# Second graph convolution multiplies by its weights at the source

## The chip, the core and the metric

The kernel runs on one core of one Trainium2 chip. The metric is the device time of one execution in microseconds (us). All data are 32-bit floats. The engines are TensorE (PE; PEld is its loading of weights), VectorE (DVE), ScalarE (ACT), GpSimd (POOL) and SyncE (SP), which work on instruction streams of their own and tell each other by semaphores. SyncE issues plain transfers (DMA), GpSimd issues gathers and scatters by a list of indices.

## The reference

There are 100,000 nodes with 128 features (x) and 50,000 edges (src, dst) sorted by dst. Four layers follow each other, each ending in a layer norm of x plus the layer: a graph attention, a dense attention along edges, a two-step graph convolution (GCN), and a tensor-product layer on edges. The change is in the third, which is

```python
def _gcn_norm(edge_index, num_nodes):
    loop = jnp.arange(num_nodes)
    src = concatenate([edge_index[0], loop]); dst = concatenate([edge_index[1], loop])
    deg = segment_sum(ones_like(dst), dst, num_nodes)
    dinv = where(deg > 0, rsqrt(deg), 0.0)
    return src, dst, dinv[dst] * dinv[src]

def _gcn_layer(x, src, dst, norm, W, b, num_nodes):
    h = x @ W
    return segment_sum(h[src] * norm[:, None], dst, num_nodes) + b

x1 = relu(_gcn_layer(x,  src, dst, norm, W0, b0, N))
x2 = relu(_gcn_layer(x1, src, dst, norm, W1, b1, N))
x  = _layernorm(x + x2)
```

Each node also has an edge to itself. A node to which no edge leads has the degree 1, so for it a layer is a plain x W + b, and both layers follow from its own row alone.

## The kernel before

**Two kinds of row.** The kernel sorts the 100,000 nodes by whether an edge leads to them. There is a row per edge ("edge rows", of which the last of each destination holds that node's result; lastB marks it), and a row for every node computed as if it had no edges ("default rows"). A table in DRAM has both; an index picks the one that is valid. The stages run one after the other: prepare, scores_and_sort, gat_softmax (1345 to 3310 us of the profile), gat_sums with the attention's first layer (to 3820), attention_scores (to 4530), attention_softmax with its second layer (to 4932), gcn_first (to 5518), gcn_second (to 6128), final_edges (to 7444). Names in the profile are stage and tile: gsm_ is gat_softmax; both GCN stages print as gs_ in the profile, and are gs0_ and gs1_ in the lists of instructions.

**gat_softmax (from L943)** does two things at once. GpSimd gathers 392 x 128 scores (98 items of four gathers, L987) and, after a softmax over them on VectorE, scatters the results (L994). Beside that the other engines compute all default rows to their end: 196 items (HALVES) of 512 nodes. Of an item TensorE turns x into a transposed layout (tp, L1135), multiplies by w0 with the features on the partitions (zp, L1141), ScalarE applies bias b0 and relu (zT, L1045). Of zT TensorE makes two things: it turns it back (zr, L1147), which ScalarE copies (L1050) and SyncE stores as z, the row that gcn_second gathers; and it puts the bias b1 into hp by a product of a row of ones with b1 (L1150) and adds zT w1 (L1152). VectorE computes y = relu(hp) + x (L1090) and measures it (L1309 to L1323), ScalarE takes the root (sd, L1055 and L1057), VectorE makes the scale and offset (rs, nb, L1342 to L1101), ScalarE applies them (o, L1352), SyncE stores o. The first 100 slots (SPLIT) run ahead of the softmax and the rest after it.

**Order.** `pipeline` gives each engine a list of parts with a lag each: in slot s the engine does part f for item s - lag, in the order of the list. TensorE has (second, 2), (first, 1), (turn, 0); ScalarE apply 4, root 3, copy_z 2, relu 1, copy 0; VectorE scale 3, add 2; SyncE load_x 0, store_z 3, store_o 5. After the first 16 slots four slots are the body of a hardware loop. A tile has four or two buffers, and `wait_item(engine, sem, t, u, back)` waits until the item that many before has passed.

**gcn_first (from L1746)** has 98 items of 512 edge rows. GpSimd gathers the source rows (xs, L1768), SyncE loads the node's own row (own). TensorE turns both into one accumulation (tp, L194 and L195: `accumulate_turned`, 8 passes), VectorE scans along the edges of a destination (sc, L1820), TensorE multiplies by w0 with the edges on the partitions (hp, L1799), VectorE multiplies by dinv and adds b0 (L1827, four operations, one for each 128 edges), ScalarE applies relu and a second dinv with the mark of the last edge (dlastB, L1809, four), SyncE stores the row z. **gcn_second** (L1837) does the same with z: turning, scan, then the product by w1 (L1909) on top of b1 over the root of the degree (L1906), and then relu, x and the norm.

A 32-bit product stands in the records as two passes over TensorE, a turning as one. An item of gat_softmax has 20 passes (4 + 2 + 8 + 2 + 4), of gcn_first 16, of gcn_second 18.

## Time and profile before

| | us |
|---|---|
| runs, median (lowest to highest) | 7444.68 (7438.64 to 7454.59) |
| the profiled execution | 7446.39 |
| its span | 7444.3 |
| TensorE busy | 3669.2 (49%) |
| VectorE busy | 3558.8 (48%) |
| ScalarE busy | 2634.9 (35%) |
| GpSimd busy | 3724.6 (50%) |
| mean granted clock of TensorE | 0.699 of full speed |

The engines' shares are means over nine stages that have different limits. A line with "[0.50 <-PE ...]" says that the engine was idle 0.50 us before the instruction, and what it was waiting for; "remote" or a DMA name that has nothing to do with the instruction means that the releaser was not recognized, and "issue" that the engine waited for nothing that the profile shows. A row of a group by form ends in the idle time of the whole group before its instructions.

### The profile page before, as it was taken

The numbers are of one execution on the slowest core, as the hardware profiler recorded it, in microseconds if no ns is written. First come the engines' busy times: TensorE is split into PE (matmuls) and PEld (weight loads), VectorE is DVE, ScalarE is ACT, GpSimd is POOL, SyncE is SP. The second block draws the span as 40 slices with busy tenths as digits, with TensorE's granted clock in tenths as the row PEclk, the third lists the DMA queues.
The fourth block names the chain that finished last, engine by engine and source line by source line (L and its number), as shares of the span: only waits on it lengthen the run. The fifth ranks groups of instructions, "written<-read, shape, count | busy, mean of one in ns | idle before, by whom it ended". The sixth has DMA issues, their size and how long they took to land. (4 is left out here: it accounts for less than half of the span.)

```text
span 7444.3 us, 83670 instructions
## 1 busy us (share of the span) xinstructions
PE 3669.2 (49%) x18822; PEld 2953.8 (40%) x18822; DVE 3558.8 (48%) x12705; ACT 2634.9 (35%) x6767; POOL 3724.6 (50%) x3928
## 2 busy tenths in 40 slices
PE   2444444211793114864557875545557864344444
PEld 2444343100461003543446664435545544333443
DVE  4584444200565002567851117953336665555556
ACT  0014444100682004864543333432224442222222
POOL 4656556577003773002345552346656656555555
PEclk9755555555896557986779997766667666666667
DMA  2236666211682003664456665755557763222222
GB/s 59 63 97 184 191 182 191 58 23 19 201 261 70 21 24 108 214 189 137 130 131 158 160 156 156 199 144 137 137 133 178 182 162 79 76 72 77 75 74 66
DMA packets 1287275, 925.52 MB, mean 124 GB/s; under 512 B 163260, under 2 KB 1174241, under 8 KB 1286899
## 3 DMA queue, kind: packets, MB, share of 16 engines
q1 hardware_dynamic: 1170800, 743.88, 34.9%
q0 software_dynamic: 112896, 179.36, 10.8%
q10 hardware_dynamic: 3458, 1.02, 0.1%
q14 instruction: 88, 0.72, 0.0%
q8 instruction: 33, 0.54, 0.0%
HBM read 506.86 MB, written 422.54 MB: 125 GB/s over the span
## 5 line engine op out<-in xcount | busy, mean ns | idle before, releaser
L994 POOL DMA_INDIRECT t_alpha<-gsm_raw,gsm_edge_idx x392 | 401.0, 1023 | 587.1 <-DVE gsm_raw L1126 462.7
L1147 PE MATMUL gsm_zr<-kept_ident,gsm_zT 128*128 128x128 f32 x784 | 141.3, 307 | 923.5 <-ACT gsm_zT L1045 702.5
L1998 POOL DMA_INDIRECT out_dram<-mss_o,kept_scat_idx x392 | 390.5, 996 | 407.3 <-ACT mss_o L1352 279.0
L514 POOL DMA_INDIRECT sort_xd<-in_x_dram,kept_dst_idx x392 | 377.9, 964 | 376.3 <-DMA t_xdst<-sort_xd 195.5
L744 PE MATMUL sort_sps<-kept_wa,sort_xdT 128*128 128x4 f32 x784 | 222.3, 354 | 601.0 <-ACT sort_xsT L768 561.8
L1472 POOL DMA_INDIRECT asc_xs<-t_t,kept_idx_a x392 | 369.8, 943 | 296.2 <-issue 121.6
L1865 POOL DMA_INDIRECT gs_xs<-t_z,kept_idx_a x392 | 395.4, 1009 | 199.0 <-issue 108.2
L987 POOL DMA_INDIRECT gsm_raw<-t_al,gsm_from_idx x392 | 402.0, 1025 | 162.7 <-issue 123.1
L1147 PEld LDWEIGHTS gsm_zr<-kept_ident,gsm_zT 128*128 128x128 f32 x784 | 90.0, 151 | 973.8 <-ACT gsm_zT L1045 750.1
L1768 POOL DMA_INDIRECT gs_xs<-t_t,kept_idx_b x392 | 369.7, 943 | 203.8 <-issue 103.6
L1090 DVE SCALAR_TENSOR_TENSOR gsm_y<-gsm_hp,gsm_x 128x512 f32<-128x512 f32 x196 | 135.6, 692 | 693.3 <-remote 606.3
L744 PEld LDWEIGHTS sort_sps<-kept_wa,sort_xdT 128*128 128x128 f32 x784 | 210.4, 328 | 635.0 <-ACT sort_xsT L768 572.1
L2006 POOL DMA_INDIRECT mss_xs<-t_x,kept_idx_a x392 | 378.1, 965 | 167.3 <-issue 117.0
L2090 DVE TENSOR_TENSOR_SCAN mss_sc<-kept_cont,mss_sc,mss_tp 128x512 f32<-128x512 f32 (+1 forms) x196 | 240.3, 1268 | 446.0 <-DMA t_x<-gs_o 432.9
L516 POOL DMA_INDIRECT sort_xs<-in_x_dram,kept_src_idx x392 | 377.4, 963 | 120.2 <-issue 120.2
L1045 ACT ACTIVATE gsm_zT<-gsm_zp,kept_b0col 128x512 f32<-128x512 f32 x196 | 134.6, 687 | 736.3 <-remote 526.8
L2019 PE MATMUL mss_xtp<-kept_ident,mss_xk 128*128 128x128 f32 x392 | 84.3, 354 | 618.1 <-ACT mss_xsT L2058 585.8
L1566 DVE CUSTOM_DVE_ANT_0 asc_prod<-asc_qp,asc_xs 128x128 f32<-128x128 f32 x392 | 90.6, 287 | 539.7 <-remote 246.6
L2058 ACT COPY mss_xsT<-mss_xtp 128x512 f32<-128x512 f32 x98 | 57.4, 586 | 815.2 <-remote 696.9
L1352 ACT ACTIVATE gsm_o<-gsm_y,gsm_nb,gsm_rs 128x128 f32<-128x128 f32 x784 | 323.4, 489 | 16.3 <-issue 16.0
L1352 ACT ACTIVATE sort_o<-sort_x,sort_nb,sort_rs 128x128 f32<-128x128 f32 x792 | 312.2, 487 | 0.0
L1391 POOL TENSOR_TENSOR l_xb<-l_x,kept_bias 128x512 f32<-128x512 f32 x98 | 129.0, 1318 | 365.6 <-DMA l_x<-t_xdst 364.9
(530 smaller groups left out, 12378.0 us busy)
## 6 DMA issues: line engine op xcount, KB each, us to landing
t_t<-sort_o SPq DMA_DIRECT2D x66, 792.0 KB
t_x<-gsm_o SPq DMA_DIRECT2D x196, 264.0 KB
sort_x<-in_x_dram SPq DMA_DIRECT2D x66, 768.0 KB
gsm_x<-t_t SPq DMA_DIRECT2D x196, 256.0 KB
t_z<-gsm_z SPq DMA_DIRECT2D x196, 256.0 KB
out_dram<-gsm_o SPq DMA_DIRECT2D x196, 256.0 KB
t_t<-l_o SPq DMA_DIRECT2D x98, 264.0 KB
t_t<-ats_o SPq DMA_DIRECT2D x98, 264.0 KB
```

The lines of the kernel that those rows point to most:

```text
L514: pool.indirect_dma_start(xd[u][:, j, :], None, A["x"], bass.IndirectOffsetOnAxis(K["dst_idx"][:, c:c + 1], 0)).then_inc(gathered[u], 16)
L516: pool.indirect_dma_start(xs[u][:, j, :], None, A["x"], bass.IndirectOffsetOnAxis(K["src_idx"][:, c:c + 1], 0)).then_inc(gathered[u], 16)
L744: pe.matmul(sps[:, j, 0:HEADS], xdT[u % 2][:, j, :], K["wa"][:, HEADS:8], start=True, stop=False)
L987: pool.indirect_dma_start(raw[:, c, 0:HEADS], None, T["al"], bass.IndirectOffsetOnAxis(from_idx[:, c:c + 1], 0)).then_inc(gathered[u], 16)
L994: pool.indirect_dma_start(T["alpha"], bass.IndirectOffsetOnAxis(edge_idx[:, c:c + 1], 0), raw[:, c, :], None).then_inc(scattered[u], 16)
L1352: ac = act.activation(norm["o"][u][:, g, :], norm["y"][u][:, g, :], ACT.Identity, bias=norm["nb"][u][:, g:g + 1], scale=norm["rs"][u][:, g ...
L1472: pool.indirect_dma_start(xs[u][:, j, :], None, T["t12"][0:EP + N], bass.IndirectOffsetOnAxis(K["idx_a"][:, c:c + 1], 0)).then_inc(gathere ...
L1768: pool.indirect_dma_start(xs[u][:, j, :], None, T["t12"], bass.IndirectOffsetOnAxis(K["idx_b"][:, c:c + 1], 0)).then_inc(gathered[u], 16)
L1865: pool.indirect_dma_start(xs[u][:, j, :], None, T["z1"], bass.IndirectOffsetOnAxis(K["idx_a"][:, c:c + 1], 0)).then_inc(gathered[u], 16)
L1998: pool.indirect_dma_start(T["out"], bass.IndirectOffsetOnAxis(K["scat_idx"][:, c:c + 1], 0), o[u][:, j, :], None, bounds_check=N - 1, oob_ ...
L2006: pool.indirect_dma_start(xs[u][:, j, :], None, T["x3"], bass.IndirectOffsetOnAxis(K["idx_a"][:, c:c + 1], 0)).then_inc(gathered[u], 16)
L2090: sn = dve.tensor_tensor_scan(sc[u][:, a, :], goes_on(K, t, u), tp[:, a].rearrange("p j i -> p (j i)"), sc[(u - 1) % BUFS][:, a, 4 * P - 1 ...
```

## The change

The row z that is stored and gathered for the second convolution is now z w1. The product with w1 is linear and the sum over the edges comes after it, so it can be made before the gather.

- **Default rows (gat_softmax).** hp = zT w1 without bias. ScalarE copies z from hp (`copy_z`, lag 3). VectorE makes bp = hp + b1 (a new operation and a new PSUM tile), waiting also for ScalarE's copy, and y = relu(bp) + x. The turning back (zr) and the bias product are gone: 14 passes instead of 20. zT has four buffers instead of two, zp two instead of one. All lags behind the product go up by one: second 3, add 3, scale 4, copy_z 3, root 4, apply 5, store_z 4, store_o 6.
- **gcn_first.** `lift` multiplies by w0 with the features on the partitions (one product of 512 columns, 2 passes). VectorE adds b0 times the root of the degree in one operation over 512 columns; the roots come as a line that SyncE loads, broadcast to 128 partitions (`load_line`). ScalarE's relu is one operation, TensorE multiplies by w1 (`multiply`, 8 passes, lag 5), and ScalarE scales out of PSUM (four Copy with dlast2B = dinv2 x last). 18 passes instead of 16. The store's lag is 9 instead of 7.
- **gcn_second.** The four products by w1 become four turnings (product with the identity, one pass each), in the same accumulation on top of b1: 14 passes instead of 18.
- **gat_sums** computes dlast2B once.

```diff
-        zT = [sb(f"zT{v}", [P, 4, P]) for v in range(2)]
+        zT = [sb(f"zT{u}", [P, 4, P]) for u in range(BUFS)]
-        zp, zr = ps("zp", [P, 4 * P]), ps("zr", [P, 4, D])
+        zp = [ps(f"zp{v}", [P, 4 * P]) for v in range(2)]
+        bp = ps("bp", [P, 4, D])
...
             def copy_z(t, u):
-                act.wait_ge(z_turned[u], t + 1)
+                act.wait_ge(multiplied[u], t + 1)
                 wait_item(act, z_stored, t, u, 4, 16)
-                act.copy(z[u][:], zr[:]).then_inc(z_copied[u], 1)
+                act.copy(z[u][:], hp[u % 2][:]).then_inc(z_copied[u], 1)
...
-            parts = [(apply, 4, HALVES), (root, 3, HALVES), (copy_z, 2, HALVES), (relu, 1, HALVES), (copy, 0, HALVES)]
+            parts = [(apply, 5, HALVES), (root, 4, HALVES), (copy_z, 3, HALVES), (relu, 1, HALVES), (copy, 0, HALVES)]
...
             def add(t, u):
                 dve.wait_ge(multiplied[u], t + 1)
+                if not is_item(t, u, 0):
+                    wait_item(dve, x_used, t, u, 1)
+                dve.wait_ge(z_copied[u], t + 1)
+                dve.tensor_tensor(bp[:], hp[u % 2][:], K["b1"][:].unsqueeze(1).broadcast_to([P, 4, D]), ALU.add).then_inc(biased[u], 1)
+                dve.wait_ge(biased[u], t + 1)
                 wait_item(dve, norm["normed"], t, u, 4)
-                dve.scalar_tensor_tensor(out=y[u][:], in0=hp[u % 2][:], scalar=0.0, in1=x[u][:],
+                dve.scalar_tensor_tensor(out=y[u][:], in0=bp[:], scalar=0.0, in1=x[u][:],
                                          op0=ALU.max, op1=ALU.add).then_inc(x_used[u], 1)
...
-            parts = [(scale, 3, HALVES), (add, 2, HALVES)]
+            parts = [(scale, 4, HALVES), (add, 3, HALVES)]
...
             def second(t, u):
                 pe.wait_ge(z_ready[u], t + 1)
-                wait_item(pe, z_copied, t, u, 1)
-                for j in range(4):
-                    tr = pe.transpose(zr[:, j, :], zT[u % 2][:, j, :], K["ident"][:])
-                tr.then_inc(z_turned[u], 1)
-                wait_item(pe, x_used, t, u, 2)
-                pe.matmul(hp[u % 2][:], K["row0"][:], K["b1"][:].unsqueeze(1).broadcast_to([P, 4, D]), start=True, stop=False)
-                for j in range(4):
-                    mm = pe.matmul(hp[u % 2][:, j, :], zT[u % 2][:, j, :], K["w1"][:], start=False, stop=(j == 3))
+                wait_item(pe, biased, t, u, 2)
+                for j in range(4):
+                    mm = pe.matmul(hp[u % 2][:, j, :], zT[u][:, j, :], K["w1"][:], start=True, stop=True)
                 mm.then_inc(multiplied[u], 1)
-            parts = [(second, 2, HALVES), (first, 1, HALVES), (turn, 0, HALVES)]
+            parts = [(second, 3, HALVES), (first, 1, HALVES), (turn, 0, HALVES)]
...
+            def load_line(t, u):
+                wait_item(sp, taken, t, u, 4)
+                roots = T["droot"][bass.ds(4 * BUFS * t + 4 * u, 4), :].rearrange("(a c) p -> a (c p)", a=1)
+                sp.dma_start(line[u][:], roots.broadcast_to([P, 4 * P])).then_inc(line_loaded[u], 16)
...
-            pipeline(sp, (load, 0), (store, 7))
+            pipeline(sp, (load, 0), (load_line, 1), (store, 9))
...
-            def multiply(t, u):
+            def lift(t, u):
                 pe.wait_ge(scanned[u], t + 1)
                 wait_item(pe, taken, t, u, 2)
-                for j in range(4):
-                    mm = pe.matmul(hp[u % 2][:, j, :], sc[u][:, j * P:(j + 1) * P], K["w0"][:], start=True, stop=True)
+                pe.matmul(zp[u % 2][:], K["w0"][:], sc[u][:], start=True, stop=True).then_inc(lifted[u], 1)
+
+            def multiply(t, u):
+                pe.wait_ge(z_ready[u], t + 1)
+                wait_item(pe, ready, t, u, 2)
+                for j in range(4):
+                    mm = pe.matmul(hp[u % 2][:, j, :], zT[u][:, j * P:(j + 1) * P], K["w1"][:], start=True, stop=True)
                 mm.then_inc(multiplied[u], 1)
-            pipeline(pe, (multiply, 2), (turn, 0))
+            pipeline(pe, (multiply, 5), (lift, 2), (turn, 0))
...
             def activate(t, u):
                 act.wait_ge(taken[u], t + 1)
+                wait_item(act, multiplied, t, u, 4)
+                act.activation(zT[u][:], y[u][:], ACT.Relu).then_inc(z_ready[u], 1)
+
+            def scale(t, u):
+                act.wait_ge(multiplied[u], t + 1)
                 wait_item(act, stored, t, u, 4, 16)
                 for j in range(4):
-                    ac = act.activation(o[u][:, j, :], y[u][:, j, :], ACT.Relu, scale=K["dlastB"][:, bass.ds(4 * BUFS * t + 4 * u + j, 1)])
+                    ac = act.activation(o[u][:, j, :], hp[u % 2][:, j, :], ACT.Copy, scale=K["dlast2B"][:, bass.ds(4 * BUFS * t + 4 * u + j, 1)])
                 ac.then_inc(ready[u], 1)
-            pipeline(act, (activate, 4))
+            pipeline(act, (scale, 6), (activate, 4))
...
             def take(t, u):
-                dve.wait_ge(multiplied[u], t + 1)
-                wait_item(dve, ready, t, u, 4)
-                for j in range(4):
-                    st = dve.scalar_tensor_tensor(out=y[u][:, j, :], in0=hp[u % 2][:, j, :],
-                                                  scalar=K["dinvB"][:, bass.ds(4 * BUFS * t + 4 * u + j, 1)], in1=K["b0"][:],
-                                                  op0=ALU.mult, op1=ALU.add)
-                st.then_inc(taken[u], 1)
+                dve.wait_ge(lifted[u], t + 1)
+                dve.wait_ge(line_loaded[u], 16 * t + 16)
+                wait_item(dve, z_ready, t, u, 4)
+                dve.scalar_tensor_tensor(out=y[u][:], in0=line[u][:], scalar=K["b0col"][:, 0:1], in1=zp[u % 2][:],
+                                         op0=ALU.mult, op1=ALU.add).then_inc(taken[u], 1)
...
-                    mm = pe.matmul(hp[u % 2][:, j, :], sc[u][:, j * P:(j + 1) * P], K["w1"][:], start=False, stop=(j == 3))
+                    mm = pe.matmul(hp[u % 2][:, j, :], lhsT=sc[u][:, j * P:(j + 1) * P], rhs=K["ident"][:], start=False, stop=(j == 3), is_transpose=True)
```

The instructions of TensorE in gat_softmax before, from one slot's w1 product (hp1) to the next's; the number in a name is the buffer:

```order
L1152 MATMUL gsm_hp1<-kept_w1,gsm_zT1 128x128 x4
L1141 MATMUL gsm_zp<-gsm_xT0,kept_w0 128x512
L1135 MATMUL gsm_tp1<-kept_ident,gsm_x1 128x128 x4
L1147 MATMUL gsm_zr<-kept_ident,gsm_zT0 128x128 x4
L1150 MATMUL gsm_hp0<-kept_b1,kept_row0 128x512
L1152 MATMUL gsm_hp0<-kept_w1,gsm_zT0 128x128 x4
```

and the changed kernel's at the same place:

```order
L1153 MATMUL gsm_hp1<-kept_w1,gsm_zT3 128x128 x4
L1147 MATMUL gsm_zp1<-gsm_xT1,kept_w0 128x512
L1141 MATMUL gsm_tp0<-kept_ident,gsm_x2 128x128 x4
L1153 MATMUL gsm_hp0<-kept_w1,gsm_zT0 128x128 x4
L1147 MATMUL gsm_zp0<-gsm_xT0,kept_w0 128x512
```

Behind one slot's turning of x the next slot's w1 product now follows at once, of the zT that is three items back instead of two.

VectorE in gat_softmax before, from the scale and offset of one item to the statistics of the next:

```order
L1342 RECIPROCAL gsm_rs1<-gsm_sd1 128x4
L1344 SCALAR_TENSOR_TENSOR gsm_nb1<-gsm_mv1,gsm_rs1 128x4
L1098 RECIPROCAL gsm_rs11<-gsm_sd11 128x4
L1101 TENSOR_TENSOR gsm_o1<-gsm_sd1,gsm_rs11 128x4
L1090 SCALAR_TENSOR_TENSOR gsm_y2<-gsm_hp0,gsm_x2 128x512
L1309 BN_STATS gsm_stats2<-gsm_y2 128x6 x4
```

and in the changed kernel:

```order
L1344 RECIPROCAL gsm_rs0<-gsm_sd0 128x4
L1346 SCALAR_TENSOR_TENSOR gsm_nb0<-gsm_mv0,gsm_rs0 128x4
L1104 RECIPROCAL gsm_rs10<-gsm_sd10 128x4
L1107 TENSOR_TENSOR gsm_o0<-gsm_sd0,gsm_rs10 128x4
L1093 TENSOR_TENSOR gsm_bp<-gsm_hp1,kept_b1 128x512
L1096 SCALAR_TENSOR_TENSOR gsm_y1<-gsm_bp,gsm_x1 128x512
L1311 BN_STATS gsm_stats1<-gsm_y1 128x6 x4
```

The addition of b1 stands between the scale of one item and the y of the next.

TensorE in gcn_first before, from the product by w0 (hp0) into the turning of the next item:

```order
L1799 MATMUL gs0_hp0<-kept_w0,gs0_sc2 128x128 x4
L194 MATMUL gs0_tp0<-kept_ident,gs0_xs0 128x128
L195 MATMUL gs0_tp0<-kept_ident,gs0_own0 128x128
L194 MATMUL gs0_tp0<-kept_ident,gs0_xs0 128x128
L195 MATMUL gs0_tp0<-kept_ident,gs0_own0 128x128
```

and in the changed kernel:

```order
L1815 MATMUL gs0_hp0<-kept_w1,gs0_zT0 128x128 x4
L1809 MATMUL gs0_zp1<-gs0_sc3,kept_w0 128x512
L194 MATMUL gs0_tp1<-kept_ident,gs0_xs1 128x128
L195 MATMUL gs0_tp1<-kept_ident,gs0_own1 128x128
L194 MATMUL gs0_tp1<-kept_ident,gs0_xs1 128x128
```

The product by w1, of an item five back, stands ahead of the product by w0 of the item two back, and both ahead of the turning.

## Rows read from the trace of the kernel before

**Rows 1.** Busy time by stretch (windows): two fast, one slow of gat_softmax; gcn_first; gcn_second.

```profile
core 0: us, PE busy (x) PEld busy (x) DVE busy (x) ACT busy (x) POOL busy (x), PEclk, DMA share, GB/s
1875.00:2265.00 390.00, 333.86 (x1776) 221.43 (x1774) 246.58 (x1247) 317.56 (x803) 1.40 (x2) 0.96 0.76 241
2340.00:2865.00 525.00, 72.38 (x205) 45.02 (x206) 32.84 (x164) 45.87 (x102) 400.54 (x392) 0.54 0.10 26
2865.00:3310.00 445.00, 345.18 (x1706) 228.34 (x1704) 238.48 (x1208) 362.65 (x822) 0.00 (x0) 0.91 0.64 204
4932.00:5518.00 586.00, 301.95 (x1568) 284.39 (x1568) 222.83 (x495) 125.05 (x392) 369.75 (x392) 0.68 0.52 133
5518.00:6128.00 610.00, 453.47 (x1764) 312.06 (x1764) 378.22 (x1377) 282.29 (x882) 396.30 (x393) 0.67 0.67 171
```

**Rows 2.** Timeline of TensorE, one slot of the slow stretch.

```profile
start us, us, engine line op out<-in xcount [idle before <-releaser]
1592.59 1.11 PE L1147 MATMUL gsm_zr<-kept_ident,gsm_zT 128*128 128x128 f32 x4 [42.23 <-issue]
...
1595.20 1.92 PE L1152 MATMUL gsm_hp<-kept_w,gsm_zT 128*128 128x128 f32 x8
1603.68 2.07 PE L1141 MATMUL gsm_zp<-gsm_xT,kept_w 128*128 128x512 f32 x2 [6.57 <-issue]
1605.55 1.06 PE L1135 MATMUL gsm_tp<-kept_ident,gsm_x 128*128 128x128 f32 x4
```

**Rows 3.** Timeline of ScalarE, the same stretch.

```profile
1557.99 0.58 ACT L1050 COPY gsm_z<-gsm_zr 128x512 f32<-128x512 f32 x1 [8.70 <-issue]
1591.84 0.69 ACT L1045 ACTIVATE gsm_zT<-gsm_zp,kept_b0col 128x512 f32<-128x512 f32 x1 [33.27 <-remote]
...
1614.24 0.58 ACT L1050 COPY gsm_z<-gsm_zr 128x512 f32<-128x512 f32 x1 [8.70 <-remote]
```

**Rows 4.** Timeline of all engines, one fast slot of gat_softmax.

```profile
2001.71 0.69 DVE L1090 SCALAR_TENSOR_TENSOR gsm_y<-gsm_hp,gsm_x 128x512 f32<-128x512 f32 x1
...
2002.14 0.69 ACT L1045 ACTIVATE gsm_zT<-gsm_zp,kept_b0col 128x512 f32<-128x512 f32 x1 [0.50 <-PE gsm_zp L1141]
...
2002.88 0.66 PE L1147 MATMUL gsm_zr<-kept_ident,gsm_zT 128*128 128x128 f32 x4 [0.34 <-ACT gsm_zT L1045]
...
2003.89 0.16 DVE L1323 TENSOR_TENSOR gsm_mv<-gsm_mv,gsm_diff 128x4 f32<-128x4 f32 x1
...
2004.74 0.29 ACT L1055 ACTIVATE gsm_sd<-gsm_mv,kept_eps 128x4 f32<-128x4 f32 x1
...
2005.12 1.02 PE L1141 MATMUL gsm_zp<-gsm_xT,kept_w 128*128 128x512 f32 x2
...
2005.15 0.18 DVE L1342 RECIPROCAL gsm_rs<-gsm_sd 128x4 f32<-128x4 f32 x1 [1.09 <-ACT gsm_sd L1055]
...
2005.86 0.69 DVE L1090 SCALAR_TENSOR_TENSOR gsm_y<-gsm_hp,gsm_x 128x512 f32<-128x512 f32 x1
...
2006.18 0.69 ACT L1045 ACTIVATE gsm_zT<-gsm_zp,kept_b0col 128x512 f32<-128x512 f32 x1 [0.50 <-PE gsm_zp L1141]
```

**Rows 5.** Groups by form: GpSimd gathers, gcn_second, then gcn_first.

```profile
L1865 POOL DMA_INDIRECT gs_xs<-t_z,kept_idx_a x392 | 395.4, 1009 | 199.0 <-issue 108.2 <-remote 53.8 <-POOLq L93 20.9
...
L1768 POOL DMA_INDIRECT gs_xs<-t_t,kept_idx_b x392 | 369.7, 943 | 203.8 <-issue 103.6 <-DMA t_t<-sort_o 68.8 <-DMA asm_rows<-t_w 22.4
```

**Rows 6.** Timeline of VectorE and TensorE, from scan to scan in gcn_first.

```profile
5209.29 1.28 DVE L1820 TENSOR_TENSOR_SCAN gs_sc<-kept_cont,gs_sc,gs_tp 128x512 f32<-128x512 f32 x1 [6.41 <-DMA asm_rows<-t_w]
...
5210.49 1.10 DVE L1827 SCALAR_TENSOR_TENSOR gs_y<-gs_hp,kept_dinvB,kept_b 128x128 f32<-128x128 f32 x4
...
5211.73 2.04 PE L1799 MATMUL gs_hp<-kept_w,gs_sc 128*128 128x128 f32 x8 [5.50 <-DVE gs_y L1827]
...
5215.77 1.28 DVE L1820 TENSOR_TENSOR_SCAN gs_sc<-kept_cont,gs_sc,gs_tp 128x512 f32<-128x512 f32 x1 [4.17 <-DMA t_t<-sort_o]
```

**Rows 7.** Groups by form: w0 in gcn_first, PSUM addition, table load.

```profile
L1799 PE MATMUL gs_hp<-kept_w,gs_sc 128*128 128x128 f32 x784 | 173.3, 393 | 264.8 <-DVE gs_y L1827 226.0 <-issue 38.7
...
L1425 DVE TENSOR_TENSOR l_y<-l_hp,kept_totB 128x512 f32<-128x512 f32 x98 | 67.8, 692 | 40.9 <-PE l_hp L1407 30.9 <-issue 7.8
...
L1352 ACT ACT_TABLE_LOAD x23 | 29.5, 1283 | 0.4
```

More of the change, by code:

```diff
@@ L1751, in gcn_first @@
         sc = [sb(f"sc{u}", [P, 4 * P]) for u in range(BUFS)]
[L1752 removed]
+        line = [sb(f"line{u}", [P, 4 * P]) for u in range(BUFS)]
+        y = [sb(f"y{u}", [P, 4 * P]) for u in range(BUFS)]
+        zT = [sb(f"zT{u}", [P, 4 * P]) for u in range(BUFS)]
         o = [sb(f"o{u}", [P, 4, D]) for u in range(BUFS)]
         tp = [ps(f"tp{v}", [P, 4, P]) for v in range(2)]
+        zp = [ps(f"zp{v}", [P, 4 * P]) for v in range(2)]
         hp = [ps(f"hp{v}", [P, 4, D]) for v in range(2)]
         gathered, own_loaded = sems("gathered"), sems("own_loaded")
[L1757 removed]
+        turned, scanned, lifted, taken = sems("turned"), sems("scanned"), sems("lifted"), sems("taken")
+        line_loaded, z_ready, multiplied = sems("line_loaded"), sems("z_ready"), sems("multiplied")
         ready, stored, zero_set = sems("ready"), sems("stored"), sem("zero_set")
```

19 lines of the change are left out of this document (9 added, 10 removed).

## The prediction, as made before the changed kernel had run

> **What bounds the kernel now.** I read the windows by stage first. No engine is over 50% busy over the whole span, so the bound differs from stage to stage, and three stages are touched: gat_softmax (1345 to 3310 us), gcn_first (4932 to 5518), gcn_second (5518 to 6128) [rows 1]. In gat_softmax the reader is to see two kinds of stretch. While GpSimd issues its 392 scatters (2340 to 2865) TensorE is 14% busy, and it is the same while GpSimd issues as many small gathers before (about 1352 to 1876); in the stretches behind either it is 86 and 78% busy [rows 1].
>
> Why the slow stretches are slow: in the timeline TensorE's work of a slot lies between 1592.59 and 1606.6 [rows 2], but its readers start much later and evenly spread. ScalarE copies zr at 1557.99, makes zT at 1591.84 and copies the next zr at 1614.24 [rows 3]. So a slot takes 56.25 us. A slot has 20 TensorE passes (4 turning z, 2 bias, 8 w1, 2 w0, 4 turning x; a 32-bit product counts two): 2.81 us each. From the zr reader to the zT reader lie bias, w1 and w0, 12 passes: 33.85 us, 2.82 each. From zT to the next zr lie 8 passes, 22.4 us, 2.80 each. TensorE's completions come out late and in order here, at a pace per pass, while GpSimd issues transfers; I do not know why, only that the pace fits both gaps.
>
> The Trainium skill ("TensorE: Matmul & The Clock Gate", "The cost: per-tile semaphore tail") has completion increments that serialize, each at 26.3 ns. By a price per increment a slot would go from 4 to 3 of them, 42.2 us, and 525 us would hold 12.4 slots where I count 13.3 below, and the gain would shrink by some 8 us; the 26.3 ns is a hundredth of what the rows show, and the two gaps above go by passes (12 to 8), not by increments (2 to 2), so the trace speaks against it.
>
> In the fast stretches a slot is 4.04 us, from zT at 2002.14 to zT at 2006.18 [rows 4]. The loop runs from ScalarE's zT to TensorE's turning of z (2002.88), bias, w1 and w0 (2005.12), and to the next zT, for which ScalarE waits 0.50 us. VectorE waits 1.09 us a slot for sd, so it has slack.
>
> In gcn_first and gcn_second GpSimd's gathers set the pace: 98 items in 586 and 610 us, 5.98 and 6.22 each. Each gather is 943 or 1009 ns, and 0.26 to 0.28 of issue (103.6 and 108.2 us over 392); beyond that GpSimd waits 68.8+22.4 = 91.2 us in one stage and 53.8+20.9 = 74.7 in the other [rows 5], for buffers that TensorE has turned. In gcn_first the way back to "turned" is seen from scan to scan: scan at 5209.29, the four scalings with dinv from 5210.49 to 5211.6, w0 at 5211.73 (TensorE idle 5.50 before it, released by VectorE's scaling), the turning, and the next scan at 5215.77 [rows 6].
>
> **gat_softmax.** Out go four turnings and the bias product, 6 of 20 passes; w1 is then read by ScalarE (as z W1) and by VectorE. A slow slot becomes 14 x 2.81 = 39.4 us, provided that the queue stays filled, which the w1 product with its lag of 3 does. 525 us hold 9.3 slots before and 13.3 after: 4.0 more in either slow stretch.
>
> Fast slots, first part: of the 2.24 us from 2002.88 to 2005.12 six of fourteen passes go, about 1 us of 4.04. In its place comes VectorE's own loop, since it now adds b1 itself: y start to the last mv 2.34 us (2001.71 to 2003.89 + 0.16), sd with two handovers 0.39, rs to y 0.71 (2005.15 to 2005.86) [rows 4], the added bias operation 0.69 as the same form with a PSUM input has in the list by form [rows 7], with its gap 0.73. That is 4.17. ScalarE's five jobs need about 3.5, so they stay below. 100 slots: before 90.7 x 4.04 = 366.4, after 86.7 x 4.17 = 361.5: -5. Second part: two table loads of 1.28 us in four slots [rows 7] put 0.64 on each slot; 101 slots, of them 91.7 fast at about 5.0. After 102 slots (one more of lag), 88.7 fast; VectorE's loop with the loads is 4.81, still under 5.0, so I take 5.05: 448 against 459, -11. The extra operation may also cost more than its cover in some slots (+2). gat_softmax: -14. Bounds: the slots won with no slot dearer -37, and rival E's slots +45.
>
> **gat_sums.** One more 128x392 operation in a linked chain: under the 0.69 of a 128x512 one, +1. (Bounds 0 and +1.)
>
> **gcn_first.** Removed per item: three of four VectorE scalings (5210.49 to about 5211.6 becomes one operation of 0.69: 0.43 off the way from scan to TensorE). The w0 product in 8 passes (1.84 us, 5211.73 to the turning) becomes one product of 2 passes on 512 columns, 2.07 as gsm_zp in the slow stretch [rows 2]: even. The w1 product (8 passes, as long again) stands at the head of TensorE's slot with lag 5, in the 5.50 us that TensorE now waits. If the way back bound every item, 98 x 0.43 = -42; no row says how often, I take half, -21. Against it: 18 passes for 16; if GpSimd's waits grow with the passes, 91.2 x 2/16 = +11. Two more slots of lag at the end, with no gathers left, about 2 us each: +4. The 98 broadcast loads (256 KB written each) go to SyncE's queue beside a 52% DMA share [rows 1]; VectorE needs the line a slot and more after its issue, cost nothing; were it late, it would be what is late next for the take. ScalarE: one relu and four scalings, under 2.3 us of 5.98. Sum -6. Bounds: -60 (most of the 91) and +75 (rival C).
>
> **gcn_second.** The w1 product of 8 passes becomes 4 turnings into the same accumulation: 18 passes to 14; at the 2.04 us that eight passes took [rows 6], some 0.23 each, TensorE loses 90 of its 453 us [rows 1]. Only GpSimd's waits can be won: between 0 and 74.7 us. In proportion to passes 74.7 x 4/18 = 17; if the way back shortens by those 4 x 0.23 us in each item, all of it. I take 30, nearer the first.
>
> **Sum**: -14 + 1 - 6 - 30 = -49. The profiled execution took 7446.4 (span 7444.3), 1.7 over the median of 7444.7; -49 gives 7397, and I say 7398.
>
> **Rivals.**
> A, more of it: all of gcn_second's waits go (-75), the way back gains in gcn_first what I halve (-27): 7446 - 14 - 75 - 27 + 1 = 7331 at the full, 7355 as its middle. For it: TensorE's idle time before w0 is 226 us by VectorE's scaling in gcn_first [rows 7]. Against: GpSimd's waits are short stretches that late completions cause, not only the way.
> B, the chain moves but the pace stays: completions in both gcn stages are held back until GpSimd pauses, so a shorter queue wins nothing there: -14 + 1 + 4 + 11 - 5: 7443. For it: the late completions of gat_softmax under the same kind of work of GpSimd [rows 2, 3]; against: the turning that began near 5213.6 was read at 5215.77, promptly [rows 6].
> C, slower: gcn_first's w1 product stands ahead of the turning in TensorE's in-order queue and waits for z_ready and for the scaled output two items back. If ScalarE, itself waiting for late completions of the product, is late, then turning, "turned" and GpSimd wait behind it, and an item scales with its passes: 5.98 x 18/16 = +0.75, x 98 = +73; with gcn_second at -17, gat_softmax -14: 7446 + 73 + 4 - 17 - 14 = 7492. It decides from where ScalarE's answer takes more than a slot of 6 us over the lag; the slot's spare now is 5.5 us, so against it.
> D, slow stretches do not follow the passes (GpSimd's pace sets the slot whatever is in it): the 4 + 4 slots go, +37: 7434.
> E, slower: TensorE's clock. Granted clock is 0.96 and 0.91 in the fast stretches, 0.67 to 0.70 in gcn stages with a looser queue [rows 1]. TensorE loses 6 of 20 passes; should it fall to 1.2 GHz there, w1, w0 and turning take 1.92, 2.07 and 1.06 [rows 2], less some overlap, so slots of about 4.6 and 5.3: +37 and +22 more, 7457. The Trainium skill ("TensorE: Matmul & The Clock Gate", "Part 1: The HAM clock gate (the "warmup" mystery)") has the throttled state as the default, which activity releases; by that the removal costs clock. The trace agrees in direction (0.54 in the slow stretch [rows 1]).
>
> **How the numbers follow.** Forecast 0.40, A 0.15, B 0.15, C 0.10, D 0.10, E 0.10. What this kernel's measurement can tell from no change is about 0.2%, 15 us: 7430 to 7460. Faster: all of A, nearly all of the forecast and part of D, 0.58; same: B and half of D and E, 0.21; slower: C, rest of E and what I have not seen, 0.21. The range 7340 to 7475 leaves out C and the far end of A.
>
> **What would show it.** Slow stretch: zr is gone, and y starts 39 to 40 us apart; 56 would be D. At 2000 us slots of 4.1 to 4.2 with VectorE no longer waiting over 0.5 for sd and a granted clock above 0.9; 4.5 and a low clock would be E. GpSimd's gather rows: issue idle unchanged, waits 80 to 95 in gcn_first and 40 to 50 in gcn_second; near zero in both is A, unchanged in both is B, above 150 in gcn_first is C. I am wrong if gcn_first's waits rise by more than gcn_second's fall, or if the load of x, for which no row shows a landing time, holds the fast slots: its way is one slot shorter now.

## The result, and the profile after

The changed kernel takes 7494.45 us (median of 9 runs, 7463.45 to 7503.09) against 7446.75 for the kernel before (10 runs, 7438.64 to 7466.27): a ratio of 1.0058, 95% interval 1.0045 to 1.0072. It is 0.6% slower, where I forecast 0.6% faster, and the time lies above my range of 7340 to 7475. Its profiled span is 7491.0 us, 46.7 more than before.

Where it lies, by the first gather or scatter of each stage in the two traces (us):

| stretch | before | after | difference |
|---|---|---|---|
| gat_softmax, first gather to first scatter | 987.8 | 1014.9 | +27.2 |
| first scatter to the last y of the default rows | 963.4 | 982.3 | +18.9 |
| gcn_first, to the first gather of the next stage | 585.5 | 588.2 | +2.7 |
| gcn_second, the same | 608.6 | 602.1 | -6.5 |

These make +42.3 of the 46.7. The rest lies in the other stages, mostly in the last one, which the change does not touch; in four traces of one other chip below that stage took 1344 to 1359 us, so 4 us in a pair of traces tell nothing. So the loss is in gat_softmax, and the gains that I forecast for the GCN stages are mostly not there.

The windows of the changed kernel: the fast stretch of the first half, the slow and the fast stretch of the second half, gcn_first, gcn_second (columns as in [rows 1]):

```profile
1890.00:2288.00 398.00, 254.29 (x1164) 165.47 (x1164) 292.98 (x1261) 303.73 (x757) 0.00 (x0) 0.84 0.72 222
2367.00:2892.00 525.00, 64.25 (x208) 44.78 (x208) 55.80 (x237) 63.58 (x139) 399.48 (x391) 0.54 0.13 34
2892.00:3349.00 457.00, 264.70 (x1138) 175.79 (x1138) 287.52 (x1235) 350.01 (x785) 0.98 (x1) 0.79 0.61 189
4977.00:5565.00 588.00, 376.75 (x1764) 284.76 (x1764) 184.80 (x199) 166.82 (x490) 369.83 (x392) 0.77 0.68 176
5565.00:6168.00 603.00, 421.99 (x1372) 259.98 (x1372) 378.49 (x1379) 281.66 (x882) 397.72 (x393) 0.59 0.65 172
```

TensorE's granted clock is 0.84 and 0.79 in the fast stretches, where it was 0.96 and 0.91 [rows 1]. In the stretch of the scatters 16 y are made instead of 12, and VectorE does 55.80 us of work instead of 32.84, a part of it the added operation. In gcn_second the clock is down to 0.59.

The slow stretch, ScalarE's timeline:

```profile
1541.96 0.69 ACT L1046 ACTIVATE gsm_zT<-gsm_zp,kept_b0col 128x512 f32<-128x512 f32 x1 [6.64 <-issue]
1552.46 0.58 ACT L1041 COPY gsm_xT<-gsm_tp 128x512 f32<-128x512 f32 x1 [9.81 <-DMA t_t<-sort_o]
...
1574.15 0.59 ACT L1051 COPY gsm_z<-gsm_hp 128x512 f32<-128x512 f32 x1 [19.19 <-remote]
1581.39 0.69 ACT L1046 ACTIVATE gsm_zT<-gsm_zp,kept_b0col 128x512 f32<-128x512 f32 x1 [6.65 <-issue]
```

From zT to zT it is 39.43 us, 14 passes of 2.82 us. From zT to xT lie the 4 turnings of x (10.50 us), to the copy of z the 8 passes of w1 (21.69), from there to zT the 2 passes of w0 (7.24): less even than the whole slot, but in the order of the passes. My step on this held to 0.1%: 39.4 forecast. The first half ran 12 slow slots (9 before).

The fast slot did not hold. The changed kernel's timeline, two slots:

```profile
2063.26 0.69 DVE L1096 SCALAR_TENSOR_TENSOR gsm_y<-gsm_bp,gsm_x 128x512 f32<-128x512 f32 x1
...
2063.40 0.66 PE L1141 MATMUL gsm_tp<-kept_ident,gsm_x 128*128 128x128 f32 x4 [2.26 <-DMA gsm_x<-t_t]
...
2064.14 0.59 SPq L1014 DMA_DIRECT2D gsm_x<-t_t  x1
...
2067.68 0.66 PE L1141 MATMUL gsm_tp<-kept_ident,gsm_x 128*128 128x128 f32 x4 [0.21 <-DMA gsm_x<-t_t]
...
2068.37 0.58 ACT L1041 COPY gsm_xT<-gsm_tp 128x512 f32<-128x512 f32 x1 [0.18 <-PE gsm_tp L1141]
...
2068.85 1.65 ACT L1354 ACTIVATE gsm_o<-gsm_y,gsm_nb,gsm_rs 128x128 f32<-128x128 f32 x4
...
2070.40 0.28 ACT L1056 ACTIVATE gsm_sd<-gsm_mv,kept_eps 128x4 f32<-128x4 f32 x1
...
2070.81 0.18 DVE L1344 RECIPROCAL gsm_rs<-gsm_sd 128x4 f32<-128x4 f32 x1 [0.53 <-ACT gsm_sd L1056]
...
2071.55 0.70 DVE L1093 TENSOR_TENSOR gsm_bp<-gsm_hp,kept_b 128x512 f32<-128x512 f32 x1
2072.29 0.69 DVE L1096 SCALAR_TENSOR_TENSOR gsm_y<-gsm_bp,gsm_x 128x512 f32<-128x512 f32 x1
...
2072.36 0.66 PE L1141 MATMUL gsm_tp<-kept_ident,gsm_x 128*128 128x128 f32 x4 [2.11 <-DMA gsm_x<-t_t]
...
2073.17 0.59 SPq L1014 DMA_DIRECT2D gsm_x<-t_t  x1
```

Here is to be seen what I named and did not price, the way of the load of x. y ends at 2063.95; only then is its x free, and SyncE issues the load at 2064.14. TensorE turns the loaded x at 2067.68, 3.54 us after the issue. ScalarE copies xT at 2068.37, and since its queue is in order, only then applies (2068.85, four operations), takes the root (2070.40); VectorE scales (2070.81), adds b1 (2071.55) and makes y at 2072.29. From y to y along that way are 9.03 us, and two slots pass in them: 4.52 a slot. The turning at 2072.36 waits 2.11 us for its load, and 50 of the 82 turnings in this stretch wait over 1.5; before, no turning of the fast stretch of the first half had idle time ahead of it, as in

```profile
2001.94 0.60 PE L1135 MATMUL gsm_tp<-kept_ident,gsm_x 128*128 128x128 f32 x4
```

From the first y behind the last slow slot the median distance of y in the first half's fast stretch is 4.54 (before 4.13), the mean 4.58 over 83 slots (before 4.07 over 88); two slots together take 9.18 in the mean and never less than 8.85. Ahead of them lies one slot of 17.9 us in which the queue of the slow stretch empties; it is in none of the means.

The groups by form of the changed kernel (columns as in [rows 5]):

```profile
L1884 POOL DMA_INDIRECT gs_xs<-t_z,kept_idx_a x392 | 397.4, 1014 | 194.7 <-issue 109.7 <-remote 45.3 <-POOLq L93 20.0
...
L1774 POOL DMA_INDIRECT gs_xs<-t_t,kept_idx_b x392 | 369.8, 943 | 207.5 <-issue 106.6 <-DMA t_t<-sort_o 80.5 <-DMA asm_rows<-t_w 11.3
...
L1141 PE MATMUL gsm_tp<-kept_ident,gsm_x 128*128 128x128 f32 x784 | 162.2, 342 | 281.2 <-DMA gsm_x<-t_t 280.9
```

Against [rows 5] GpSimd's waits in gcn_first are 80.5 + 11.3 = 91.8 us (before 91.2), in gcn_second 45.3 + 20.0 = 65.3 (before 74.7); with the releasers that are not printed, all idle time but the issue is 85.0 there, before 90.8. The third row is the load's way again: 280.9 us of TensorE idle ahead of turning x, released by the load.

### The profile page after: what moved, and what is told of

The parts are those of the page before. It is cut to its first block and busy times, and to the rows that moved or that the text cites. A ratio compares the mean times of both kernels' runs of the same rounds, so it can differ in the third digit from the quotient of the medians.

```text
span 7491.0 us, 81192 instructions
## 1 busy us (share of the span) xinstructions
PE 3532.5 (47%) x17450; PEld 2785.7 (37%) x17450; DVE 3664.5 (49%) x12608; ACT 2688.3 (36%) x6865; POOL 3716.2 (50%) x3928
## 5 line engine op out<-in xcount | busy, mean ns | idle before, releaser
L1147 PE MATMUL gsm_zp<-gsm_xT,kept_w 128*128 128x512 f32 x392 | 284.9, 818 | 973.5 <-issue 830.6
L1147 PEld LDWEIGHTS gsm_zp<-gsm_xT,kept_w 128*128 128x128 f32 x392 | 80.7, 255 | 985.2 <-issue 837.4
L1093 DVE TENSOR_TENSOR gsm_bp<-gsm_hp,kept_b 128x512 f32<-128x512 f32 x196 | 137.2, 700 | 533.6 <-remote 341.6
L1344 DVE RECIPROCAL gsm_rs<-gsm_sd 128x4 f32<-128x4 f32 x196 | 34.8, 178 | 627.6 <-issue 360.8
L1841 DVE TENSOR_TENSOR_SCAN gs_sc<-kept_cont,gs_sc,gs_tp 128x512 f32<-128x512 f32 (+1 forms) x98 | 125.2, 1278 | 394.6 <-DMA t_t<-sort_o 318.3
```

The source lines that it names most:

```text
L1147: pe.matmul(zp[u % 2][:], K["w0"][:], xT[u % 2][:].rearrange("p j i -> p (j i)"), start=True, stop=True).then_inc(z_made[u], 1)
```

## The experiments

All are compared with the kernel before, run on the same chip each time; the chips differ by over 1%, so ratios are compared, and durations of stages only as said. The theories at the start: the load's way sets the fast slot (rivals: the added VectorE operation by itself; TensorE's lower clock), and GpSimd's waits in the GCN stages do not follow TensorE's passes, since completions come out when GpSimd pauses (rival: the way back that I had priced).

**Only gat_softmax changed** (gsm_only): the kernel before with the parts of the diff that touch gat_softmax.

> The kernel before with the changed gat_softmax alone; both GCN stages stay as they were (so the second convolution applies w1 twice on default rows). If the whole loss is made in gat_softmax, as the two profiles say (its two halves are 27 and some 11 to 19 us longer), this is 38 to 50 us slower than the kernel before. If the GCN stages make part of the loss, it is 20 to 35 slower only.

Measured 1.0071, interval 1.0055 to 1.0088: +53 us, above the 38 to 50 that I gave it. Its fast slots are near the changed kernel's, mean 4.56 (4.58) and median 4.46 (4.54). The whole loss is made there.

**Only the GCN stages changed** (gcn_only): the other parts of the diff.

> The kernel before with the changed gcn_first and gcn_second alone (default rows are stored without w1). Theory of the pause (completions of TensorE come out when GpSimd pauses, so GpSimd's waits do not follow the passes): -8 to +5 us against the kernel before. My forecast's theory of the way back and the passes: -36 us. GpSimd's waits in the two stages: about 90 and 65 us by the first, 85 and 45 by the second.

Measured 0.9983 (0.9972 to 0.9995), -13 us with 4 to 21 in the interval. By first gathers gcn_first took 596.0 us against 594.8 in gsm_only on the same chip, gcn_second 611.8 against 615.6: -2.6 together, beside -3.8 in the first pair of traces. The time moved a little more than the stages show; either is far from the -36 of my forecast. GpSimd's waits did not follow either: 91.0 + 9.7 = 100.7 and 66.3 + 19.6 = 85.9 us, where the stages of the kernel before have 100.7 and 79.7 in gsm_only. Here the pause theory was near, though the median lies outside the -8 to +5 that I gave it; where the other 10 us come from, no trace shows.

**The load's way relieved** (relief):

> The changed kernel with ScalarE's copy of xT one slot later (lag 1), TensorE's w0 product and ScalarE's relu at lag 2 instead of 1; no instruction more or less. Theory of the load's way: y frees x, the load of x lands 3.5 us later, turning and xT stand before the next slot's scaling; with a slot of slack that loop is gone, a fast slot goes from 4.74 (median 4.55) to VectorE's loop of 4.2 to 4.3, and the whole is 35 to 60 us faster than the changed kernel, about even with the kernel before (7435 to 7455). Rival, the added VectorE operation itself or TensorE's lower clock sets the slot: 4.6 to 4.75 still, no gain over 10 us.

```diff
-            parts = [(apply, 5, HALVES), (root, 4, HALVES), (copy_z, 3, HALVES), (relu, 1, HALVES), (copy, 0, HALVES)]
+            parts = [(apply, 5, HALVES), (root, 4, HALVES), (copy_z, 3, HALVES), (relu, 2, HALVES), (copy, 1, HALVES)]
...
-            parts = [(second, 3, HALVES), (first, 1, HALVES), (turn, 0, HALVES)]
+            parts = [(second, 3, HALVES), (first, 2, HALVES), (turn, 0, HALVES)]
```

Measured 0.9963 (0.9949 to 0.9977): 0.94% under the changed kernel's 1.0058, some 70 us, and 0.4% faster than the kernel before. No instruction was taken out. Its timeline:

```profile
2061.01 0.59 SPq L1014 DMA_DIRECT2D gsm_x<-t_t  x1
...
2063.59 0.70 DVE L1093 TENSOR_TENSOR gsm_bp<-gsm_hp,kept_b 128x512 f32<-128x512 f32 x1
2063.94 0.58 ACT L1041 COPY gsm_xT<-gsm_tp 128x512 f32<-128x512 f32 x1
2064.32 0.69 DVE L1096 SCALAR_TENSOR_TENSOR gsm_y<-gsm_bp,gsm_x 128x512 f32<-128x512 f32 x1
...
2064.58 0.66 PE L1141 MATMUL gsm_tp<-kept_ident,gsm_x 128*128 128x128 f32 x4 [1.87 <-DMA gsm_x<-t_t]
...
2067.03 0.18 DVE L1344 RECIPROCAL gsm_rs<-gsm_sd 128x4 f32<-128x4 f32 x1 [0.36 <-ACT gsm_sd L1056]
...
2067.79 0.70 DVE L1093 TENSOR_TENSOR gsm_bp<-gsm_hp,kept_b 128x512 f32<-128x512 f32 x1
...
2068.52 0.69 DVE L1096 SCALAR_TENSOR_TENSOR gsm_y<-gsm_bp,gsm_x 128x512 f32<-128x512 f32 x1
```

y at 2064.32 and 2068.52, a slot of 4.20, VectorE's own loop as forecast (4.17). The load still takes 3.57 us from issue (2061.01) to turning (2064.58, with 1.87 of idle), but ScalarE copies that xT a slot later and nothing waits. The gain is larger than I wrote because both halves win. Against gsm_only, which ran on the same chip: 83 slots at 4.26 instead of 4.56 (-25 us), and in the second half 82 at 4.76 instead of 5.23 (-39). TensorE is still idle for 268.0 us ahead of turning x, released by the load (280.9 in the changed kernel): this idle time by itself did not cost the 70 us, but what stood behind it in ScalarE's queue.

**Without the addition of b1** (no_bias):

> The changed kernel without VectorE's addition of b1 in gat_softmax (default rows lack b1). The load's way, two slots of together 9.03 us, is shorter by 0.74 us and a slot 4.15 to 4.3, 30 to 45 us faster than the changed kernel. If the added operation binds by VectorE's own loop (4.17 with it, 3.43 without), a slot falls under 4.0, 60 us faster. If TensorE's clock alone sets it, nothing changes.

```diff
-                dve.tensor_tensor(bp[:], hp[u % 2][:], K["b1"][:].unsqueeze(1).broadcast_to([P, 4, D]), ALU.add).then_inc(biased[u], 1)
-                dve.wait_ge(biased[u], t + 1)
...
-                dve.scalar_tensor_tensor(out=y[u][:], in0=bp[:], scalar=0.0, in1=x[u][:],
+                dve.scalar_tensor_tensor(out=y[u][:], in0=hp[u % 2][:], scalar=0.0, in1=x[u][:],
...
-                wait_item(pe, biased, t, u, 2)
+                wait_item(pe, x_used, t, u, 2)
```

Measured 0.9968 (0.9956 to 0.998), 0.89% under the changed kernel, some 67 us. The median slot is 4.20 (mean 4.21); the load's way shorter by 0.74 over two slots gives (9.03 - 0.74) / 2 = 4.15, VectorE's own loop would have given 3.43. The 67 us are more than the 30 to 45 of that theory and would by themselves fit the 60 of its rival; the slot decides between them. So leaving out an operation brings no more than moving a copy by a slot: the operation cost because it stood on the load's way.

**More passes in the changed kernel** (after_18):

> The changed kernel; in gat_softmax two of the four w1 products are made twice, 18 passes a slot instead of 14, none of them on the way from y through the load of x to the next y. Theory of the load's way: a fast slot stays 4.7 (mean; 4.55 median), whatever the clock does; theory of the clock: more work raises the granted clock from 0.86 towards 0.96 and the slot falls to 4.3 or less. Slow slots are a third point for the pace per pass: 18 x 2.816 = 50.7 us; by completion increments (three a slot, unchanged) they would stay 39.4. In all 20 to 30 us slower than the changed kernel, a ratio of 1.009 to 1.010.

```diff
                 wait_item(pe, biased, t, u, 2)
+                for j in range(2):
+                    pe.matmul(hp[u % 2][:, j, :], zT[u][:, j, :], K["w1"][:], start=True, stop=True)
                 for j in range(4):
```

Measured 1.0071 (1.0047 to 1.0096), so 0.13% over the changed kernel, less than I had put down. The slow slots, in VectorE's timeline, 50.68 us apart:

```profile
1589.49 0.69 DVE L1096 SCALAR_TENSOR_TENSOR gsm_y<-gsm_bp,gsm_x 128x512 f32<-128x512 f32 x1
...
1640.17 0.69 DVE L1096 SCALAR_TENSOR_TENSOR gsm_y<-gsm_bp,gsm_x 128x512 f32<-128x512 f32 x1
...
1690.86 0.69 DVE L1096 SCALAR_TENSOR_TENSOR gsm_y<-gsm_bp,gsm_x 128x512 f32<-128x512 f32 x1
```

and the fast stretch of the first half:

```profile
1916.00:2300.00 384.00, 258.71 (x1513) 184.12 (x1514) 295.43 (x1271) 302.39 (x763) 0.00 (x0) 0.95 0.74 232
```

50.68 is 18 passes of 2.816, beside 56.2 for 20 and 39.42 for 14: three points on one line through zero, with the number of completion increments unchanged between two of them. In the fast stretch four passes more raised the clock from 0.86 to 0.95 (the 0.84 of the row further up has the slot in it in which the queue empties), and the slot hardly moved. The fast stretches of all kernels, from the first y behind the last slow slot to the last y (us):

| kernel | first half, mean | median | granted clock | second half, mean |
|---|---|---|---|---|
| before | 4.07 | 4.13 | 0.99 | 4.85 |
| changed | 4.58 | 4.54 | 0.86 | 5.25 |
| gsm_only | 4.56 | 4.46 | 0.87 | 5.23 |
| relief | 4.26 | 4.20 | 0.94 | 4.76 |
| no_bias | 4.21 | 4.20 | 0.97 | 4.89 |
| after_18 | 4.54 | 4.50 | 0.95 | 5.20 |

The changed kernel's own trace says the same of the clock: of its pairs of slots the 24 that had the full clock throughout took 9.03 us in the mean, all of them 9.18. So of the 0.51 us that a slot of the first half is dearer, some 0.32 are the load's way (4.58 over 4.26), some 0.19 are what is left with the load's way relieved, VectorE's loop (4.20) above all, and the clock has less than 0.1 in the two. At 83 slots the load's way is 27 us and the clock 6 at most. after_18 is a single trace of another chip, so 0.04 us between two means is within doubt; that 0.95 of the clock did not bring 4.3 is not.

**Passes in the GCN stages** (gcn_passes), on the kernel before:

> The kernel before; in gcn_first the first two of the four w0 products are made twice (16 passes become 20), in gcn_second the four w1 products are left out (18 become 10). Theory of the pause (GpSimd's wait is the time that TensorE's held-back completions need to come out, and a pause lets them all out): first gather to first gather gcn_first stays within 8 us of the 595 us that both kernels took on this chip, gcn_second within 15 of its 613. Theory of the way back (a pass costs 0.21 us on the way from scan to the next gather): gcn_first +60 to +80, gcn_second -60 to -75 (down to GpSimd's own 504 plus the start). Passes in proportion to the waits, as my forecast had it: +23 and -33.

```diff
+                for k in range(2):
+                    pe.matmul(hp[u % 2][:, k, :], sc[u][:, k * P:(k + 1) * P], K["w0"][:], start=True, stop=True)
...
-                pe.matmul(hp[u % 2][:], root[u][:], blocks[:], start=True, stop=False)
+                mm = pe.matmul(hp[u % 2][:], root[u][:], blocks[:], start=True, stop=True)
...
-                for j in range(4):
-                    mm = pe.matmul(hp[u % 2][:, j, :], sc[u][:, j * P:(j + 1) * P], K["w1"][:], start=False, stop=(j == 3))
```

```profile
4917.00:5502.00 585.00, 324.43 (x1960) 310.77 (x1960) 221.34 (x496) 125.16 (x392) 369.81 (x392) 0.78 0.52 133
5502.00:6101.00 599.00, 386.70 (x980) 202.20 (x980) 377.19 (x1375) 282.29 (x882) 394.73 (x392) 0.50 0.66 173
```

gcn_first, with 20 passes for 16, took 585.2 us by first gathers; on the same chip it took 584.1 in the paced kernel below that keeps before's GCN stages. gcn_second, with 10 passes for 18, took 598.7 against 606.8. So four passes more cost 1 us in 98 items, eight fewer give 8: the pause theory, and neither the way back (+60, -60) nor the proportion (+23, -33). The whole kernel is at 0.9983 (0.997 to 0.9997).

**GpSimd paced by the dense pipeline** (paced_relief):

> The relieved kernel (copy lag 1, w0 and relu lag 2); GpSimd's gathers and scatters of gat_softmax wait, before each item of four, until TensorE has turned x of the dense slot four items back. Theory of the pause: completions held back while GpSimd issues come out within some 1.2 to 2 us of a pause, as in the GCN stages, so a slot of the slow stretch takes 5.0 of gathers plus a pause, 6.5 to 8 us instead of 39.4; 94 of 98 slots run beside the gathers, each half of the stage is 5.0 + 13 slots less long: about 98 x 7 = 690 instead of 525 + 87 x 4.26 = 895, so 150 to 250 us less in each half and 7000 to 7200 in all. Rival, the completions are paced at 2.8 us a pass whatever GpSimd does between (a fixed rate while gathers are in flight): a slot stays near 39 us, GpSimd is held to it, and the kernel is far slower (98 x 39 = 3800 us a half). Second rival, a pause that releases one completion chain only: slots of 10 to 15 us, slower by 100 to 1000 us.

```diff
             for q in range(ITEMS):
                 u = q % BUFS
                 wait_item(pool, gathered, q // BUFS, u, 4, 64)
+                if q >= 4 and q % 1 == 0:
+                    pool.wait_ge(turned[(q - 4) % BUFS], (q - 4) // BUFS + 1)
...
                 wait_item(pool, scattered, q // BUFS, u, 4, 64)
+                if q >= 4 and q % 1 == 0:
+                    pool.wait_ge(turned[(SPLIT + q - 4) % BUFS], (SPLIT + q - 4) // BUFS + 1)
```

The first wait stands before the gathers, the second before the scatters; `q % 1 == 0` is always true.

Measured 6817.08 us against 7443.8 on that chip, ratio 0.9159 (0.9134 to 0.9183): 627 us less than the kernel before, of which the relieved kernel's 0.9963 explains some 28; the other 600 come from waits that GpSimd's own work does not need. GpSimd's timeline in the stretch of the gathers:

```profile
1573.54 0.94 POOL L990 DMA_INDIRECT gsm_raw<-t_al,gsm_from_idx  x1 [0.30 <-issue]
1576.71 0.94 POOL L990 DMA_INDIRECT gsm_raw<-t_al,gsm_from_idx  x1 [2.22 <-issue]
1577.96 0.94 POOL L990 DMA_INDIRECT gsm_raw<-t_al,gsm_from_idx  x1 [0.30 <-issue]
1579.20 0.95 POOL L990 DMA_INDIRECT gsm_raw<-t_al,gsm_from_idx  x1 [0.30 <-issue]
1580.46 0.94 POOL L990 DMA_INDIRECT gsm_raw<-t_al,gsm_from_idx  x1 [0.30 <-issue]
1582.50 0.94 POOL L990 DMA_INDIRECT gsm_raw<-t_al,gsm_from_idx  x1 [1.09 <-PE gsm_tp L1145]
```

Here GpSimd is idle 2.22 or 1.09 us after four gathers instead of 0.30, and in that time the completions come out. The pauses are uneven: over the stage the median idle time before an item is 1.8 us for gathers and 1.3 for scatters, a quarter of the items have none beyond the 0.30 and a quarter over 2.5. Its groups by form:

```profile
L999 POOL DMA_INDIRECT t_alpha<-gsm_raw,gsm_edge_idx x392 | 380.3, 970 | 332.2 <-issue 120.2 <-DVE gsm_raw L1136 99.0 <-DMA t_t<-sort_o 50.9
...
L990 POOL DMA_INDIRECT gsm_raw<-t_al,gsm_from_idx x392 | 371.0, 946 | 282.0 <-issue 114.9 <-DMA t_t<-sort_o 53.2 <-DVE gsm_from_idx L1084 39.5
```

The windows over the gathers and over the scatters:

```profile
1400.00:1960.00 560.00, 313.10 (x1232) 200.93 (x1232) 310.99 (x1329) 320.93 (x797) 335.00 (x356) 0.74 0.58 168
2062.00:2673.00 611.00, 341.12 (x1307) 216.15 (x1308) 330.06 (x1411) 402.22 (x892) 378.21 (x390) 0.73 0.55 165
```

The 392 gathers take 612.6 us from first to last instead of 523.8 (6.25 an item instead of 5.3), but nearly all of the dense slots pass beside them: TensorE is busy 56% of the window, against 14% [rows 1], and from first gather to first scatter it is 712.5 us instead of 987.8. The slot is even under the 6.5 to 8 us that I expected, and 6817 us is under my 7000 to 7200. Both rivals, a fixed rate while gathers are under way and one completion for each pause, are out.

**The same pacing on other kernels.** The same two waits on the kernel before (paced_before):

> The kernel before with the same pacing of GpSimd. Theory of the pause: its slot of 20 passes takes hardly more than one of 14 now, 7 to 8.5 us, so this too is 200 to 450 us faster than before. If each pass keeps a price in the pause, it is slower than the paced relieved kernel by 98 x 2 x 6 passes x that price.

Measured 0.9204 (0.9173 to 0.9236), 591 us less than the kernel before and more than the 200 to 450 that I gave it, with nothing changed but GpSimd's two waits. Gathers 631.5 us from first to last, scatters 626.6, against 612.6 and 612.5: six passes more cost 19 and 14 us, 0.02 to 0.03 us a pass, a hundredth of 2.82. On the changed kernel as it is (paced_after):

> The changed kernel with its own lags, GpSimd of gat_softmax paced as in the paced relieved kernel. With the pauses nearly all slots run beside the gathers at 6.2 us or more, where a way of 4.5 us a slot through the load of x is covered: it is within 10 us of the paced relieved kernel (ratio 0.915 to 0.918 to the kernel before). If the load's way adds to the pause, a slot is 0.3 to 0.5 longer, 0.922 to 0.926.

Measured 0.9181 (0.9152 to 0.9211): gathers 616.5, scatters 617.7. It is at the upper edge of the 0.915 to 0.918 that I gave it, and its interval leaves out the rival's 0.922: the load's way is covered when a slot takes 6.3 us. Paced at every second item (paced2_relief), each wait changed in this way:

```diff
-                if q >= 4 and q % 1 == 0:
-                    pool.wait_ge(turned[(q - 4) % BUFS], (q - 4) // BUFS + 1)
+                if q >= 5 and q % 2 == 0:
+                    pool.wait_ge(turned[(q - 5) % BUFS], (q - 5) // BUFS + 1)
```

> As the paced relieved kernel, with the wait before every second item only (for the slot five items back). Theory of the pause: two slots need two rounds of completions, so the pause of every second item is longer, 10.0 + 5 to 7 us for two slots, about even with the kernel paced at each item. If a pause lets one slot out only, it is slower than that.

Measured 0.9224 (0.9193 to 0.9256), gathers 639.4, scatters 617.7: somewhat slower in the one half, not telling on the other. A second wait in the middle of each item (paced_half), in the loop over its four gathers:

```diff
                 for c in range(4 * q, 4 * q + 4):
+                    if c == 4 * q + 2 and q >= 7:
+                        pool.wait_ge(multiplied[(q - 7) % BUFS], (q - 7) // BUFS + 1)
```

> The paced relieved kernel with a second wait in the middle of each item, for the w1 product seven items back (which is reported ahead of the turning four back). If a pause must only let out what is queued, and two short ones let the chain of a slot start earlier, a half of the stage falls from 612 to 580 or less; if every pause has a cost of its own of about a microsecond, it rises to 650 to 700.

Measured 0.9202 (0.9179 to 0.9224), gathers 619.5, scatters 618.6: neither of the two cases that I had written down; it does nothing that can be told from noise. Waiting for two items back (paced_lag2):

```diff
-                if q >= 4 and q % 1 == 0:
-                    pool.wait_ge(turned[(q - 4) % BUFS], (q - 4) // BUFS + 1)
+                if q >= 2:
+                    pool.wait_ge(turned[(q - 2) % BUFS], (q - 2) // BUFS + 1)
```

> The paced relieved kernel waiting for the turning of two items back instead of four. The state that repeats is the same, one pause for each slot, only the start is held more: within 0.3% of the paced relieved kernel. If the pauses have to be longer because GpSimd runs less ahead, a half of the stage is over 640 us.

Measured 0.919 (0.9168 to 0.9212), gathers 631.3, scatters 620.8: 0.34% over the paced relieved kernel where I had 0.3, which the interval does not tell apart, and under the rival's 640. Of these five kernels only the one paced at every second item has an interval clear of the paced relieved kernel's, and three of them ran on another chip than it did; I do not rank the rest.

## Why the prediction was wrong

**Right.** The pace per pass of the slow stretches: 39.4 forecast, 39.43 measured; that either slow stretch would hold some 4 slots more (12 for 9, 16 for 12). VectorE's loop of 4.17: the relieved kernel has it (4.20). The load line, the relu and the scaling of gcn_first together cost no more than the 1 to 3 us by which that stage is longer. I had written that I would be wrong if the load of x held the fast slots.

**Wrong, and it decided: the price of a fast slot of gat_softmax.** My step was "VectorE's own loop ... That is 4.17 ... ScalarE's five jobs need about 3.5, so they stay below". I summed loops of two engines and left the one that goes over four: y, SyncE's load, turning, ScalarE's queue, VectorE. In the kernel before this way had three slots; the lag of `add` went from 2 to 3 while x kept its four buffers, so it had two, and the added operation stood on it. At 9.03 us for two slots the slot is 4.52. I left it out since no row gave a landing time; that TensorE's turning of x had no idle time ahead of it told only that the load was covered before. The forecast has -5 and -11 us for the two halves, the table +27.2 and +18.9: it is short by 32 and 30. In the first half 83 slots at 4.58 instead of 4.17 are 34 of it. In the second 82 slots at 5.25 instead of 5.05 are 16, and 85 slots of the kernel before at 4.85, which I had at 5.0, another 13.

**The clock (rival E).** E came near by its numbers and not by its cause. It had slots of 4.6 and 5.3 and 7457 in all, and its sign, "4.5 and a low clock", is what the changed kernel's profile shows at first sight: 4.54 with 0.86. But the load's way has the same sign, and with the clock back at 0.95 the slot stayed at 4.54 in the mean (after_18). The clock did fall, from 0.99 to 0.86, and is worth 6 us at most in the first half. The Trainium skill ("TensorE: Matmul & The Clock Gate", "Part 1: The HAM clock gate (the "warmup" mystery)") has it that activity releases the throttle; by that rule a slot with fewer passes loses clock, and four useless passes bring it back: the trace agrees, 0.86 to 0.95 with after_18.

**The GCN stages.** "If GpSimd's waits grow with the passes" (+11), half of the way back (-21), and 30 of gcn_second's 74.7: all rest on the idea that GpSimd waits for TensorE's work. It waits for TensorE's completions to come out, and for that it must stop issuing; the pause is as long with 20 passes as with 16 in gcn_first, and hardly shorter with 10 than with 18 in gcn_second. Rival B had just this and 7443 as its time; it missed gat_softmax as the forecast did. gcn_first -6 forecast, +2.7 measured; gcn_second -30, -6.5. Nor did TensorE lose the 90 us of work that I took off in gcn_second: its busy time fell from 453.47 to 421.99, with the granted clock down from 0.67 to 0.59.

**What I had not drawn from my own reading.** I had written that completions come out late "while GpSimd issues transfers" and that I did not know why, and used it only to count 4 slots and for rival B, against which I held that the turning was read promptly at 5215.77 [rows 6]. The same rows allowed the question what happens when GpSimd stops, and GpSimd's timeline of the kernel before has the answer:

```profile
5213.16 0.94 POOL L1768 DMA_INDIRECT gs_xs<-t_t,kept_idx_b  x1 [0.30 <-issue]
5215.91 0.94 POOL L1768 DMA_INDIRECT gs_xs<-t_t,kept_idx_b  x1 [1.81 <-DMA t_t<-sort_o]
```

GpSimd stood still from 5214.10 to 5215.91, and the turning was read in that pause. The row spoke for B and not against it. Such pauses are worth some 600 us here, against 43 for everything that the change did.

**Open.** Why completions of TensorE are held back while GpSimd issues indirect transfers, and which part of that issuing does it, was not tried; no run tells whether the pause works by itself or by the gathers that land in it. ScalarE's completions were read at once in the same stretch: zT, made from 1591.84 to 1592.53 [rows 3], was turned from 1592.59 [rows 2]. Nor was it tried whether the sorting stage and the last stage, where GpSimd pauses anyway, could be paced better.
